# Values of a batch from 24 wide products, copied out of PSUM in four pieces a bank

### Which function is being tuned?

```python
v = (x @ Wv + bv).reshape(B, S, H, hd).transpose(0, 2, 1, 3)      # B, S, D = 16, 512, 256
scores = jnp.where(band, einsum('bhqd,bhkd->bhqk', q, k) * inv_sqrt, -1e+30)
out = jnp.einsum('bhqk,bhkd->bhqd', softmax(scores), v)
```

### What does the change do?

Before, a bank took 48 products of 64 stationary columns (64 tokens) by 128 moving columns (half of the weights' columns), one for each half of the array. Now it takes 12 products of 128 tokens by all 256 columns. The result then lies in PSUM with 128 different tokens over the partitions, so ScalarE brings it into the layout of `v` in four pieces of 64 partitions and 256 elements. Two of the four read one half of the partitions and write the other. The bank is released after the last piece. Weights, splits, scale, the layout of `v` and the order of the rounds stay.

```diff
--- before.py
+++ after.py
@@ -818,8 +818,12 @@
                     wait(act, s_pv, ROUNDS * (b - 2))
                 bank, _, full = job("V", b, k)
                 act.wait_ge(s_full[bank], full)
-                nc.scalar.activation(v[b % 3][:, 4 * k:4 * k + 4, :, 0:HD].rearrange("p j u d -> p (j u) d"),
-                                     p_sh[:, bank, :].rearrange("p (n d) -> p n d", d=HD), ACT.Copy, scale=unscale[:, 2:3]).then_inc(s_free[bank], 1)
+                for odd in range(2):
+                    for half in range(2):
+                        blocks = p_sh[Q * odd:Q * odd + Q, bank, :].rearrange("p (t h u d) -> p h t u d", t=2, h=2, d=HD)[:, half]
+                        last = nc.scalar.activation(v[b % 3][Q * half:Q * half + Q, 4 * k:4 * k + 4, :, 0:HD].rearrange(
+                            "p (t o) u d -> p o t u d", o=2)[:, odd], blocks, ACT.Copy, scale=unscale[Q * odd:Q * odd + Q, 2:3])
+                last.then_inc(s_free[bank], 1)
 
             def exps(b, n):
                 r = ROUNDS * b + n
@@ -1260,14 +1264,12 @@
 
                 terms = [(xh, keep["wv_hi"]), (xh, keep["wv_lo"]), (xl, keep["wv_hi"])]
                 bank = shared("V", b, k)
-                for j in range(4):
-                    q0 = Q * (4 * k + j)
+                for t in range(2):
+                    q0 = 2 * P * k + P * t
                     for term, (x, w) in enumerate(terms):
                         for c in range(NC):
-                            for half in range(2):
-                                last = nc.tensor.matmul(p_sh[Q * half:Q * half + Q, bank, P * j:P * j + P], x[b % 2][:, c, q0:q0 + Q],
-                                                        w[:, c, P * half:P * half + P], start=(term == 0 and c == 0),
-                                                        stop=(term == 2 and c == NC - 1), tile_position=(0, Q * half), skip_group_check=True)
+                            last = nc.tensor.matmul(p_sh[:, bank, D * t:D * t + D], x[b % 2][:, c, q0:q0 + P], w[:, c, :],
+                                                    start=(term == 0 and c == 0), stop=(term == 2 and c == NC - 1))
                 last.then_inc(s_full[bank], 1)
 
             def masked_scores(scores, n, left, right, depth):
```

### Where does the old version spend its time?

The page is one execution under the profiler, slowest core; times in us unless marked ns, Lnnn a source line. Parts: engine busy times, 40 slices in busy tenths (PEclk is TensorE's granted clock), DMA queues, the critical chain, the costliest instruction groups (busy, mean ns, idle before and its releaser), DMA issues. The chain is left out here.

```text
span 1477.7 us, 46474 instructions
## 1 busy us (share of the span) xinstructions
PE 1262.8 (85%) x18157; PEld 910.0 (62%) x18157; DVE 924.1 (63%) x1999; ACT 830.0 (56%) x1464; POOL 687.8 (47%) x683
## 2 busy tenths in 40 slices
PE   4698988888889888887887751999999999999996
PEld 4365555445545554554454320888888888888885
DVE  7255766576656656665677553566666666766764
ACT  1357867567557666665564631555555555555554
POOL 3132424654455347346533475244455445445445
PEclk9799999798878979888997785999999999999998
DMA  5594653645445546436343133556654575564453
GB/s 177 143 238 117 161 146 95 195 109 143 148 120 162 140 113 192 115 92 190 104 130 98 61 131 106 98 72 120 126 115 65 85 160 70 82 108 68 64 70 46
DMA packets 209962, 176.47 MB, mean 119 GB/s; under 512 B 114426, under 2 KB 174458, under 8 KB 209802
## 3 DMA queue, kind: packets, MB, share of 16 engines
q1 hardware_dynamic: 152458, 116.86, 31.4%
q0 software_dynamic: 25728, 34.17, 13.5%
q10 hardware_dynamic: 31616, 23.19, 5.9%
HBM read 66.95 MB, written 89.89 MB: 106 GB/s over the span
## 5 line engine op out<-in xcount | busy, mean ns | idle before, releaser
L1019 DVE TENSOR_REDUCE mx<-p_max 128x4 f32<-128x496 f32 (+1 forms) x248 | 213.1, 859 | 220.6 <-PE p_max L1287 164.6
L829 ACT ACTIVATE probs<-p_exp,unscale 128x736 f32<-128x736 f32 (+1 forms) x256 | 210.6, 823 | 146.9 <-PE p_exp L1287 112.6
L1562 PE MATMUL p_h<-xt_parts,w_hi 128*128 128x256 f16 x1824 | 273.8, 273 | 3.2 <-DVE xt_parts L1650 3.2
L1654 DVE SCALAR_TENSOR_TENSOR t<-p_h,b,t 128x256 f32<-128x256 f32 x272 | 130.8, 483 | 161.6 <-ACT t L1601 150.0
L1699 POOL DMA_INDIRECT out<-yw,tokens x136 | 212.0, 1559 | 28.1 <-POOL tick L1698 18.2
L1698 POOL TENSOR_TENSOR tick<-tick 128x1 f32<-128x1 f32 x136 | 82.9, 609 | 267.8 <-ACT yw L1618 267.8
L1601 ACT ACTIVATE t<-p_h,b,undo 128x256 f32<-128x256 f32 x272 | 148.2, 559 | 88.2 <-PE p_h L1562 81.3
L1562 PEld LDWEIGHTS p_h<-xt_parts,w_hi 128*128 128x128 f16 x1824 | 177.9, 98 | 25.4 <-DVE t L1654 4.5
L1562 PE MATMUL p_h<-xt_parts,w_lo 128*128 128x256 f16 x912 | 174.0, 273 | 0.0
L1321 PE MATMUL p_out<-probs,v 64*32 64x184 f32 (+1 forms) x4096 | 161.4, 352 | 8.7 <-issue 6.1
L687 POOL TENSOR_TENSOR qk_lo<-qf,qk_hi 128x512 f16<-128x512 f32 x64 | 73.8, 1157 | 168.2 <-ACT qk_hi L813 168.2
(11 more groups left out here) (266 smaller groups left out, 2596.2 us busy)
## 6 DMA issues: line engine op xcount, KB each, us to landing
qk_dram<-qk_hi SPq DMA_DIRECT2D x128, 128.0 KB, 2.5
qs<-qk_dram SPq DMA_DIRECT2D x64, 192.0 KB, 4.5
ks<-qk_dram SPq DMA_DIRECT2D x64, 192.0 KB, 4.9
x_in<-in_x SPq DMA_DIRECT2D x64, 128.0 KB, 2.6
qk_dram<-qk_lo SPq DMA_DIRECT2D x64, 128.0 KB, 2.4
w_mat<-in_W ACTq DMA_DIRECT2D x32, 256.0 KB
out<-x_sb SPq DMA_DIRECT2D x64, 128.0 KB
w_split<-w_first_hi SPq DMA_DIRECT2D x24, 256.0 KB
```

The lines of the kernel that those rows point to most:

```text
L829: nc.scalar.activation(probs[r % 3][:, :, 0:hi - lo].rearrange("p (e s) w -> p e s w", e=2), p_exp[:, :, 0:2 * WIN].rearrange("p e (s w) - ...
L1019: nc.vector.tensor_reduce(out=maxes, in_=max_buffer(r, p_max, p_exp)[:, :, 0:2 * WIN].rearrange("p e (s w) -> p e s w", s=2)[:, :, :, 0:hi ...
L1562: last = nc.tensor.matmul(p_h[:, m % KC, k, :], w[e][a][:, k, HID * c + P * m:HID * c + P * m + P], xt[:, x, c, :], start=(n == 0 and c == ...
L1654: nc.vector.scalar_tensor_tensor(t3[m // 2][:, m % 2, :], p_h[:, m % KC, 1, :], kept["b13"][:, 1, e, m:m + 1], t1[m][:], ALU.add, ALU.mult ...
```

### What were the times without the change?

| | before |
|---|---|
| median of three runs | 1495.57 us |
| profiled execution, its own time | 1479.41 us |
| its span | 1477.7 us |
| mean granted TensorE clock | 0.905 of full |
| TensorE busy | 1262.8 us (85%) |
| TensorE weight loads | 910.0 us (62%), 18157 instructions |
| VectorE busy | 924.1 us (63%) |
| ScalarE busy | 830.0 us (56%) |
| GpSimd busy | 687.8 us (47%) |

### What was predicted before the run?

Rounds 0 and 1 were taken as bound by TensorE's instruction supply, ScalarE close behind. Some 2.3 us gained in round 0, round 1 about even, gave 37 us over sixteen steps; a third off left 25 us: 1471 us, range 1450 to 1494.

### Did it help?

The kernel needs nearly the same time, 0.43% more.

The changed kernel took 1502.07 us in the median against 1495.06 us for the kernel before, a ratio of 1.0043 with a 95% interval of 1.0023 to 1.0064: slower by some 6.5 us. That ratio leaves out executions more than 1.5% above the fastest of the same kernel, so it is not exactly that of the medians. The profiled execution took 1493.62 us (span 1491.9 us); that of before, at 1479.41 us, happened to lie 16 us under its median, so the distance of the two profiles, 14 us, is not that of the kernels. The profiles are used here for where time goes, the timed runs for how much.

What follows compares the result with a forecast made beforehand.

Steps and rivals of the forecast that it cites:

- What bounds the stretch: Rounds 0 and 1 of a step: bound by TensorE's supply of instructions, with 54.0 us of issue idle, ScalarE close behind.
- No gain in streaming: Values' products on TensorE: streaming is not shortened, a bank being 3,072 column times before and after.
- the wait of 3.25 us: Round 0, ScalarE waiting for the first bank: it goes, against up to 1.0 us more copying, gaining some 2.3 us.
- a third off the result: Sixteen steps' 37 us cut to 25 us, as part of the starving only moves to the scores behind.
- its price of 21 to 31 us: ScalarE's copies in 32 banks: 0.65 to 1.0 us more a bank, on the path ahead of the next exponentials.
- 415 ns a piece: ScalarE's copy of 256 elements, between 278 ns for 128 and 687 ns for 512; four pieces make 1.66 us.
- The strongest way named: All starving moves to the scores behind, following transfers; longer copies stand alone in the chain: about 1515 us; chance of slower 0.13.

### Why was the prediction wrong?

The prediction was 1471 us (1450 to 1494), 25 us faster; the kernel took 1502.07 us against 1495.06 us. The main cause is shown by three kernels that take the change apart, each as a share of the kernel before and set right for the number of expert tiles, which changes with the values: the wide products with the single old copy took 0.987, the same with four pieces that stay in their partitions 0.997, the full change 1.0043. So the wide products gave 19 us, cutting the copy in four took back 14 us, and writing two of the four across partitions, by which every piece writes another half of the partitions than the piece before, took 11 us more: a loss of 6.5 us. With the intervals of the three ratios put together, the 14 us may be 5 to 24 us and the 11 us 5 to 18 us; their signs hold. The attention part alone, which holds no expert tile, took 849.5, 866.3 and 881.4 us in the one profiled execution of each, so 17 and 15 us apart. By themselves, over the old narrow products, four straight pieces cost 22 us (1.0149).

- **What bounds the stretch.** The prediction had rounds 0 and 1 bound by TensorE's supply of instructions with ScalarE close behind. That holds as far as it was tested. With the wide products, and 36 products of a single column a bank added to bring the number of instructions back to the old one, the kernel took 1.0175 of before (set right), some 45 us more than without them, and the padding alone had 40.6 us of issue idle. So the number of instructions counts, beside up to 21 us that the padding takes by its length. Whether the columns count too stays open: with 2 of the 12 wide products left, 34 us of streaming less, the kernel took 0.991, no better than with all twelve, but TensorE's granted clock in steps 3 to 12 was 0.82 in place of 0.90. The clock, which the prediction left out, moved with the variants: 0.85 before, 0.88 after, 0.84 with the padding. How much of a gain or loss is the clock's and how much the supply's is not separated.
- **No gain in streaming.** Right: TensorE's busy time was 1269.0 us against 1262.8 us.
- **The gain: the wrong step.** The prediction let the wait of 3.25 us go in round 0 of each of sixteen steps, and took a third off the result for starving that moves on. Its net of 25 us, with its price of 21 to 31 us added, is a gross gain of some 50 us; measured is 19 us. First, most of the starving did move: ahead of the values' products the issue idle fell by 38.2 us, and ahead of the weighing of the values it rose by 29.6 us. In the step looked at, ScalarE's bank was full at 445.9 us and it still stood 2.67 us up to 450.3 us, when TensorE's starving ended too; four scatters of GpSimd ran in that stretch. The source lies there: with GpSimd's first four scatters of a step moved some 11 rounds on, round 0 fell from 6.96 to 5.22 us, and rounds 11 to 13 grew by 4.4 us together. Second, one step was multiplied by sixteen. Sixteen times 3.25 us is 52 us, but all waits of the copy for the values' products came to 37.5 us, in 17 waits, by the very row that the prediction shows; and values are computed in fifteen steps, the first batch's in the lead-in. Rounds 0 of steps 0 to 2, which have no scatters yet, took 3.1 to 4.1 us before and had nothing to give; those of step 13 and later took 4.6 us at most.
- **The price: its parts mis-sized, its sum right by luck.** Forecast were 415 ns a piece with an overlap of 0.1 us at best, 21 to 31 us in all, every bit of it on the path. A piece took 449 to 471 ns, and in the changed kernel none overlapped the one before: 1.9 us a bank against 0.69 us, 39 us in 32 banks. On the path were 14 and 11 us, 25 us together, since part of the 39 us falls into ScalarE's idle time. So the forecast price came out because two errors cancel. The 415 ns lie on a line between two copies of which only the longer reads its scale from memory. The Trainium skill's page "ScalarE: Activation LUTs", under "What ACT_TABLE_LOAD costs", gives 186 ns and 0.833 ns an element, 93 ns more for a scale that is read from memory, and an overlap of about 93 ns between neighbours; worked out for 256 elements that is 492 ns, an estimate from that page. The trace has 449 to 471 ns, a little less. The overlap agrees where a piece stays in the half of the one before (starts 356 to 375 ns apart, so some 0.09 us), and is gone where the half changes (462 to 484 ns), which the page does not say.
- **The price where nothing is won back.** Left out was the lead-in. There the two banks' copies stood alone in the chain: the first exponentials came 5.8 us later, 2.6 us by the copies, and most of the rest by TensorE, whose clock had fallen to 1.2 GHz behind the waits, so that eight products took 3.78 us in place of 1.99 us. In steps 0 to 2 each round 0 grew by 0.7 to 1.4 us.
- **The other side.** The strongest way named, that the starving moves as it follows the transfers and the longer copies stand alone, is what happened in its larger part; its time of 1515 us was too high, since the wide products by themselves did gain 19 us.

### What carries over to other kernels?

Idle time put down to the supply of instructions belongs to a stretch of time, not to the group of instructions that it is listed at: look whether it lasts as long when the engine is at something else, what transfers run then, and which repetitions of the loop show it, before it is counted as a gain. Hold one step times the number of steps against the total that the profile gives for the same wait. Price a copy that is cut in pieces by the distance of the starts of neighbouring pieces, one pair at a time and not by a mean, and count every place where it stands alone in the chain. An experiment that takes work off TensorE can change its clock; compare the granted clock before the work is called free. An experiment that spoils values can change the amount of work behind it where work depends on data; count it before comparing.

### What did the runs show of the hardware?

- ScalarE copies of 64 partitions by 256 elements out of PSUM, 449 to 472 ns each, start 356 to 375 ns apart when a copy reads and writes the same half of the partitions as the one before, and 462 to 484 ns apart when the half changes, in every bank of the changed kernel and of its straight form. A change of the written half alone is enough; a change of the read half alone was not measured. Four copies that each take another pair of read and written half, as here, have a change at every step, in whatever order they stand.
- 36 products of 64 stationary and one moving column took 0.66 us, 18 ns each, when supplied, and starved for 40.6 us over the kernel. While four of GpSimd's scatters and a load of `qs` were under way, TensorE got some 1 to 5 products every 0.7 to 1.5 us. The Trainium skill's page "Runtime: NRT & Kernel Launch", under "Instruction fetch mechanics", has each engine fetch its instructions ahead by a DMA queue of its own, and calls the fetch hidden. If it is the fetch that starves here, the measurements do not agree with the second while scatters run. That it is the fetch, and not the semaphores, fits the padded kernel but was not shown by itself.
- ScalarE and VectorE stood still over 2.7 and 3.9 us up to nearly the same moment, 450.34 and 450.40 us, in the step shown, with their inputs ready by the profile. Whether they starve in the same way or a signal came late stays open.
- Behind a wait of 1.9 us and one of 0.8 us in the lead-in, with 1.1 us of work between them, TensorE's clock was 0.50 over 4.2 us; before the change, with a wait of 0.6 us there, it stayed at 1.00.
